# A graph network's first stages: four stages in sequence rewritten as one block that handles projections and edge lists side by side

## What was changed

The layer norm, the projections, the edge lists and the windows become one block, `front`. Nodes are handled in seven groups of up to four tiles, whose engines' streams are interleaved. Queries and keys are projected once for 512 nodes at a time; their high and low parts are stored once each, and attention loads each of the parts twice, by four DMAs for the keys and four for each row of queries, in place of one each. The edge lists are read straight from the inputs: destinations into 98 rows of 512, and windows by copies from the inputs in DRAM, with a small tile for the padded tail. The first edge of each window is compared where its row lies, and TensorE adds up the comparisons by products with a column of ones. The padded lists in DRAM, which only a fallback and the later weighted sums use, are stored without anything in the block waiting for them but its end. The splitting of the weights' table and the store of the tables move into the block of `build_adjacency`, on POOL and SP.

```diff
-def layernorm_relu(nc, name, x, h, sq):
...
-def attention_inputs(nc, c, x_dram, qW, kW, vW, xh_dram, q_dram, k_dram, v_dram):
...
-def edge_lists(nc, c, src, dst, weight, src_pad, dst_pad, dst_ext, w_pad, src_cols, dst_cols, w_cols, same_dram, win_dram, first_row):
...
-def adjacency_windows(nc, c, win_dram, first_row, tables, tables_dram, overflow):
...
+FRONT_GROUPS = [(t, min(4, T - t)) for t in range(0, T, 4)]
+ROWS = NBLK
+STARTS = BLK * PHASES // P
...
+def front(nc, c, x_dram, qW, kW, vW, src, dst, weight, xh_dram, qk_dram, v_dram, src_pad, dst_pad, src_cols, dst_cols, w_cols,
+          same_dram, win_dram, tables, overflow):
...
+        parts = sb("parts", [D, 2, 2, NP], F16)
...
+        first, limit, below = sb("first", [ROWS, STARTS], F32), sb("limit", [P, LIMITS], F16), sb("below", [ROWS, STARTS, LIMITS], F16)
+        zero_rows, far_rows = sb("zero_rows", [PAD_ROWS, P], I32), sb("far_rows", [PAD_ROWS, P], I32)
...
+        @block.sync
+        def _(sp):
+            sp.wait_ge(pads_made, PADS_DST)
+            sp.dma_start(dst_i[0:OWN_ROWS, 1:1 + BLK], blocks(dst)).then_inc(dst_loaded, 16)
...
+            for n, edge_list in enumerate(lists):
+                sp.dma_start(tail[n:n + 1, 0:E - TAIL], flat(edge_list[TAIL:E])).then_inc(tail_loaded, 16)
+            by_phase = win_dram.rearrange("(c j) l p -> j l c p", j=PHASES)
+            whole = [len(range(j, TAIL_ROW, PHASES)) for j in range(PHASES)]
+            for n, edge_list in enumerate(lists):
+                for j in range(PHASES):
+                    at = j * P // PHASES
+                    sp.dma_start(by_phase[j, n, 0:whole[j], :], edge_list[at:at + whole[j] * P].rearrange("(c p) -> c p", p=P)).then_inc(windowed, 16)
+            sp.wait_ge(tail_loaded, 48)
+            for j in range(PHASES):
+                at, rows = j * P // PHASES + whole[j] * P - TAIL, WROWS // PHASES - whole[j]
+                sp.dma_start(by_phase[j, :, whole[j]:whole[j] + rows, :],
+                             tail[:, at:at + rows * P].rearrange("l (c p) -> l c p", p=P)).then_inc(windowed, 16)
+            sp.dma_start(dst_i[1:OWN_ROWS + 1, 0:1], dst[BLK - 1:OWN_ROWS * BLK].rearrange("(q e) -> q e", e=1)[0:(OWN_ROWS - 1) * BLK + 1:BLK, :],
...
+            for g in range(0, G, 2):
+                last = min(g + 1, G - 1)
+                tiles, nodes = slice(tiles_before(g), tiles_to(last)), slice(cols(g).start, cols(last).stop)
+                sp.wait_ge(lo_made, 2 * last + 2)
+                sp.dma_start(qk_dram[:, :, nodes], parts[:, :, :, nodes].rearrange("p i a n -> p (i a) n")).then_inc(stored, 16)
+                sp.wait_ge(v_kept, last + 1)
...
+            for n, (dram, tile) in enumerate(((src_cols, src_t), (dst_cols, dst_t), (w_cols, w_t))):
...
+            add(0)
             pool.wait_ge(row_ready, 1)
+            pool.wait_ge(windowed, 16 * PHASES * 4)
             for u in range(GT):
                 for w in range(WIN):
                     nc.gpsimd.indirect_dma_start(edges[:, u, w, :, :].rearrange("p l e -> p (l e)"), None, win_dram.rearrange("r l p -> r (l p)"),
+                                                 bass.IndirectOffsetOnAxis(ap=row_i[:, u, w:w + 1], axis=0)).then_inc(gathered[u], 16)
+            for g in range(1, 4):
+                add(g)
+            for u in range(GT):
+                lanes(u)
+            for g in range(4, G):
+                add(g)
+            pool.wait_ge(rows_loaded, 64)
+            nc.gpsimd.tensor_copy(src_f[:, :], src_i[:, :]).then_inc(cast, 1)
+            nc.gpsimd.tensor_scalar(dst_f[:, :], dst_i[:, 1:1 + BLK], float(NP - 1), None, ALU.min).then_inc(cast, 1)
...
+            def queries_and_keys(g):
+                pe.wait_ge(copied, g + 1)
+                for i, (bank, made) in enumerate(((q_ps, q_made), (k_ps, k_made))):
+                    if g >= 1:
+                        pe.wait_ge(lo_made, 2 * g - 1 + i)
+                    nc.tensor.matmul(bank[0:D, 0:width(g)], w_in[i][:, :], hT[:, g % 2, 0:width(g)], start=True, stop=True).then_inc(made, 1)
...
+            for m in range(STARTS):
+                pe.wait_ge(compared, m + 1)
+                for n in range(2 * GT):
+                    at = n // GT + n % GT * P
+                    mm = nc.tensor.matmul(counts[:, n:n + 1], below[:, m, at:at + P], c.ones16[0:ROWS, :],
+                                          start=m == n == 0, stop=m == STARTS - 1, skip_group_check=True)
+            mm.then_inc(counted, 1)
+            for s in range(G + 1):
+                if s == 1:
+                    pe.wait_ge(w_loaded, 48)
+                if s >= 1:
+                    queries_and_keys(s - 1)
+                if s < G:
+                    turn(s)
+                if s >= 1:
+                    values(s - 1)
+                if s == 1:
+                    pe.wait_ge(over_kept, 1)
+                    nc.tensor.matmul(over_ps, c.ones[:, :], any_over[:, :], start=True, stop=True).then_inc(over_summed, 1)
+                if s == 5:
+                    pe.wait_ge(lanes_ready, 1)
+                    turn_table(lane_f, 0, edge_ps[1], lanes_turned)
+                    pe.wait_ge(keys_ready, 1)
+                    turn_table(key_f, 0, edge_ps[2], keys_turned)
+                    turn_table(weight_f, 0, edge_ps[3], weights_turned)
+                if s == 6:
...
+            def keep_high(g):
+                for i, (bank, made) in enumerate(((q_ps, q_made), (k_ps, k_made))):
+                    act.wait_ge(made, g + 1)
+                    nc.scalar.activation(parts[:, i, 0, cols(g)], bank[0:D, 0:width(g)], ACT.Copy).then_inc(hi_made, 1)
...
+            for s in range(G + 1):
+                if s < G:
+                    normalise(s)
+                if s + 1 < G:
+                    root(s + 1)
+                if s >= 1:
+                    keep_high(s - 1)
+                if s < G:
+                    copy_turned(s)
+                if s >= 1:
+                    keep_values(s - 1)
+                if s == 6:
...
+            def find_windows():
+                dve.wait_ge(counted, 1)
+                then_wait(nc.vector.tensor_scalar(begin[:, :], counts[:, 0:GT], -1.0, 0.0, ALU.add, ALU.max),
+                          nc.vector.tensor_scalar(end[:, :], counts[:, GT:2 * GT], -1.0, 0.0, ALU.add, ALU.max))
+                then_wait(*[nc.vector.tensor_scalar(row_f[:, :, w], begin[:, :], float(PHASES * w), float(WROWS - 1), ALU.add, ALU.min)
+                            for w in range(WIN)])
+                nc.vector.tensor_copy(row_i[:, :, :], row_f[:, :, :]).then_inc(row_ready, 1)
+                then_wait(nc.vector.tensor_tensor(over[:, :], end[:, :], begin[:, :], ALU.subtract))
+                then_wait(nc.vector.tensor_scalar(over[:, :], over[:, :], float(PHASES * WIN), None, ALU.is_ge))
+                nc.vector.tensor_reduce(any_over[:, :], over[:, :], AX.X, ALU.add).then_inc(over_kept, 1)
...
+            def keys(u):
+                dve.wait_ge(gathered[u], 16 * WIN)
+                nc.vector.tensor_scalar(lane_i[:, u, :, :], edges[:, u, :, 1, :], P - 1, None, ALU.bitwise_and).then_inc(lanes_cut, 1)
+                then_wait(nc.vector.tensor_scalar(tile_i[:, u, :, :], edges[:, u, :, 1, :], 7, None, ALU.logical_shift_right))
+                then_wait(nc.vector.tensor_copy(tile_f[:, u, :, :], tile_i[:, u, :, :]),
+                          nc.vector.tensor_copy(key_f[:, u, :, :], edges[:, u, :, 0, :]))
+                then_wait(nc.vector.scalar_tensor_tensor(key_f[:, u, :, :], key_f[:, u, :, :], float(T), tile_f[:, u, :, :], ALU.mult, ALU.add))
+                nc.vector.tensor_scalar(key_f[:, u, :, :], key_f[:, u, :, :], offset[:, u:u + 1], None, ALU.add).then_inc(keys_ready, 1)
...
+            nc.vector.memset(eps[:, :], 1e-5).then_inc(eps_made, 1)
+            then_wait(nc.vector.tensor_scalar(limit[:, :], c.iota16[:, 0:LIMITS], float(GROUP), None, ALU.mult))
+            dve.wait_ge(dst_loaded, 32)
+            then_wait(nc.vector.tensor_copy(first[:, :], dst_i[:, 1:1 + BLK:P // PHASES]))
+            for m in range(STARTS):
+                nc.vector.tensor_scalar(below[:, m, :], limit[0:ROWS, :], first[:, m:m + 1], None, ALU.is_gt).then_inc(compared, 1)
+            measure(0)
...
+            for s in range(G + 1):
+                if s + 1 < G:
+                    measure(s + 1)
+                if s >= 1:
+                    keep_low(s - 1)
+                if s + 1 < G:
+                    scale_up(s + 1)
+                if s == 1:
+                    find_same()
+                if s == 2:
+                    scale_weights()
+                if s == 4:
+                    keys(0)
+                if s == 5:
+                    keys(1)
+                if s == 6:
+                    keep_weights(0, edge_ps[3])
+            keep_weights(1, edge_ps[2])
...
+        def _(pool):
+            nc.gpsimd.tensor_copy(weight16[:, :], tables[:, 3, :]).then_inc(split, 1)
```

(194 more changed lines are left out.)

390 lines of the change are left out of this document (101 added, 289 removed).

## The computation

```python
def reference(x, src, dst, edge_weight, qW, kW, vW, ...):      # N=3125 nodes, D=96, E=50000 edges sorted by dst
    h = relu(layernorm(x))
    # attention over the edges, 4 heads of 24 features
    q, k, v = h[src] @ qW, h[dst] @ kW, h[dst] @ vW
    e = exp(clip(sum_over_head(q * k), -10, 10))
    res = segment_sum(e / (segment_sum(e, src)[src] + 1e-8) * v, src)
    x = x + h + res
    # two pooling layers: rows are gathered by src, their maximum taken by dst
    x = x + sage_pool(relu(layernorm(x)), src, dst, ...)
    # a weighted sum over the edges (edge_weight), then 16 steps of propagation
    x = x + segment_sum((relu(layernorm(x)) @ G)[dst] * edge_weight, src) + bias
    return x + propagate(relu(layernorm(x)), src, dst, steps=16)
```

## The kernel as it stood

| | before |
|---|---|
| time, median of 3 runs | 2945.32 us (2943.74 to 2948.89) |
| time of the profiled execution | 2939.18 us, span in the profile 2937.4 us |
| PE busy in the span | 2364.5 us (80%) |
| DVE, ACT, POOL busy | 1883.5, 1220.5, 1188.1 us |
| granted TensorE clock, mean | 0.888 of full speed |

### Profiler output for the unedited kernel

One profiled execution on the slowest core, in us unless ns is written; L12 is line 12 of the kernel. 1 busy time (PEld: TensorE's weight loads), 2 busy tenths in 40 slices (PEclk: granted clock), 3 DMA queues, 4 the chain that ended last, 5 costly groups with the idle time before them and its releaser, 6 DMA issues. The chain is left out here.

```text
span 2937.4 us, 66026 instructions
## 1 busy us (share of the span) xinstructions
PE 2364.5 (80%) x25735; PEld 1835.8 (62%) x25735; DVE 1883.5 (64%) x5549; ACT 1220.5 (42%) x2928; POOL 1188.1 (40%) x1508
## 2 busy tenths in 40 slices
PE   6279979999767776666666666568799999999999
PEld 5222257777545554444344444338599999999999
DVE  6489969999777777763877777551144444444444
ACT  3089968888644444443444444330121111111110
POOL 1000069999657777773777777521000000000000
PEclk9589989999888888875888888759999999999999
DMA  2300020000344444444444444419700000000000
GB/s 84 118 17 1 1 61 12 12 13 12 65 117 118 121 123 118 118 123 91 104 114 122 122 117 122 120 47 338 223 2 2 2 2 2 2 2 2 2 2 18
DMA packets 230529, 205.05 MB, mean 70 GB/s; under 512 B 170656, under 2 KB 196642, under 8 KB 229541
## 3 DMA queue, kind: packets, MB, share of 16 engines
q1 hardware_dynamic: 197778, 155.95, 19.1%
q0 software_dynamic: 27072, 42.23, 6.5%
q10 hardware_dynamic: 5364, 2.58, 0.3%
HBM read 102.75 MB, written 100.78 MB: 69 GB/s over the span
## 5 line engine op out<-in xcount | busy, mean ns | idle before, releaser
L1563 POOL DMA_INDIRECT max_row<-table,max_src_rows x784 | 746.5, 952 | 307.8 <-issue 237.4
L2121 PE MATMUL prop<-g,adj 128*128 128x192 f16 x9216 | 771.5, 247 | 7.1 <-PEq L1792 7.1
L2121 PEld LDWEIGHTS prop<-g,adj 128*128 128x128 f16 x9216 | 760.4, 98 | 14.9 <-issue 12.4
L1473 POOL TENSOR_SCALAR e<-e 128x512 f32<-128x512 f32 (+1 forms) x625 | 365.8, 604 | 276.8 <-ACT e L1461 259.6
L1487 DVE TENSOR_TENSOR e<-e,a_ps 128x1024 f32<-128x1024 f32 (+1 forms) x313 | 371.4, 1194 | 47.1 <-PE a_ps L1398 25.1
L1666 DVE TENSOR_TENSOR_SCAN max_run<-max_same,max_run,max_col 96x512 f32<-96x512 f16 x196 | 249.7, 1274 | 235.6 <-issue 218.0
L1583 PE MATMUL max_col<-ident,max_row 128*96 128x128 f32 x784 | 152.0, 327 | 292.4 <-DMA max_row<-table,max_src_rows 292.1
L2210 ACT ACTIVATE g<-prop_state 128x96 f16<-128x96 f32 (+1 forms) x375 | 106.0, 283 | 635.9 <-DVE prop_state L2178 635.9
L1461 ACT ACTIVATE e<-s_ps 128x512 f32<-128x512 f32 (+1 forms) x625 | 335.4, 585 | 72.8 <-PE o_ps L1410 41.0
L1653 DVE TENSOR_SCALAR max_lane_w<-iota,max_tables 128x128 f16<-128x128 f16 x1200 | 325.8, 324 | 0.0
L1593 PE MATMUL max_strip_ps<-max_key_hot,max_lane_w 128*128 128x400 f16 x1200 | 316.8, 410 | 6.7 <-DVE max_lane_w L1653 5.4
(11 more groups left out here) (257 smaller groups left out, 3045.6 us busy)
## 6 DMA issues: line engine op xcount, KB each, us to landing
weights<-max_rows_w SPq DMA_DIRECT2D x100, 400.0 KB
rows_dram<-max_out SPq DMA_DIRECT2D x196, 192.0 KB
ws_w<-weights SPq DMA_DIRECT2D x50, 384.0 KB, 5.1
ws_w<-weights SPq DMA_DIRECT2D x50, 288.0 KB, 4.4
max_row<-table,max_src_rows POOLq DMA_INDIRECT x784
ws_w<-weights SPq DMA_DIRECT2D x50, 128.0 KB, 2.9
q_dram<-q_st SPq DMA_DIRECT2D x25, 96.0 KB, 1.7
k_dram<-k_st SPq DMA_DIRECT2D x25, 96.0 KB, 1.9
```

The lines of the kernel that those rows point to most:

```text
L1473: nc.gpsimd.tensor_scalar(e_tile(u), e_tile(u), math.exp(10.0), math.exp(-10.0), ALU.min, ALU.max).then_inc(clipped, 1)
L1563: nc.gpsimd.indirect_dma_start(row[n % RING][:, j, :], None, table_dram, bass.IndirectOffsetOnAxis(ap=src_rows[:, 4 * n + j:4 * n + j + 1] ...
L2121: return nc.tensor.matmul(sums(step, t), adj[:, k, t * P:(t + 1) * P], states[:, k, :], start=start and t % 2 == 0, stop=k == END - 1 and ...
```

## A guess before measuring

Up to 160.1 us, chains of transfers, dependent steps and engine meetings bound the kernel, except TensorE in the projections. The new block's 84 us saves about 76, less 3 taken back: 2945.3 - 73 is about 2872 us, range 2856 to 2892.

## On the chip

Change in run time: +66.4%.

| | before | after |
|---|---|---|
| time, median | 2945.5 us (2942.0 to 2948.89) | 4902.32 us (4898.24 to 4904.16) |
| profiled execution, span | 2937.4 us | 4892.6 us |
| instructions in the span | 66,026 | 91,484 |
| PE, DVE, ACT, POOL busy | 2364.5, 1883.5, 1220.5, 1188.1 us | 3734.6, 3246.1, 1216.9, 1689.1 us |

The ratio of after to before is 1.664 (95% interval 1.662 to 1.666). The forecast was 2872 us.

The account below looks back on a forecast made before the run.

Parts of the forecast that it names:

- The forecast's own way to a slower kernel: Attention: 25 rows of queries, each four DMAs of short pieces, late by 4 us cost 100 us, about 2972 us; slower 0.03.
- The sum for the rewritten block: Everything up to the building: 84 us in place of 160.1, a saving of about 76 us.
- the seven coupled steps: New block, after the first group is normalised: seven steps of about 6 us each, 42 us.
- turning tables and columns: New block, after the seven steps: 12 us to turn the last tables and columns.
- stores and the meeting: End of the new block: 5 us for stores and the engines' meeting.
- The projections' work: Queries and keys: TensorE about 14 us, a quarter of before; high and low parts about 8 us ScalarE, 10 us VectorE.
- The 3 us taken back: Behind the new block: 3 us lost to the tables' split beside the building and attention's loads in shorter pieces.
- the 25 us forecast: Start of the new block: 25 us until the first group is normalised and the window rows are known.
- the copies as running beside the projections: New block: window copies and gathers run beside the projections; no separate time given.

## Afterwards

### Why the prediction was wrong

**The main cause.** The change made the kernel 1957 us slower because its new counting of first edges says that a group of 16 nodes has more edges than its three windows hold, and two fallbacks run that did not run before: one makes the whole matrix again between the building and attention (the stretch grew from 20.0 to 923.3 us), the other does the weighted sums edge by edge (from 1738.5 to 2859.4 us). The group in question holds no node. The padding edges have the destination 4000; the old counting held the groups' upper limits to 3200, the new one goes on to 4096, so 37 windows of padding fall into the group from 4000 to 4016, where 12 are too many. With the limits of the node groups held to 3200, by one more operation in one instruction, the changed kernel took 2877.1 us, against 2946.3 us before. With the like instruction left out of the kernel before, that one took 4961.0 us, in one run. With the padding edges at 4096 in place of 4000 the changed kernel took 2878.8 us, again in one run. So it is the padding edges, counted into a group past the last node, and nothing else.

**The step that failed** is an unspoken one: that the new counting gives the same answer as the old. The forecast costed the block as work alone, and never asked what the result of its comparisons decides. It put all that stands behind the block at 3 us more than before; it took some 2026 us more. The trace of before shows no row of the fallbacks, which were not taken there; only the code shows two stages that are entered if `taken`, and that the line which held the upper limits to 3200 has no successor. Putting one padding edge through both expressions (4000 below 3200: no; 4000 below 4016: yes) would have found it. The forecast's own way to a slower kernel, each row of attention's queries arriving late, was sought in the durations of transfers and did not come. The page of the changed kernel with the limits held has this group for the scores (busy, mean ns; idle before, releaser):

```profile
L1426 PE MATMUL s_ps<-q_tile,k_all 96*128 96x128 f16 (+1 forms) x2500 | 190.7, 220 | 21.4 <-DMA v_all<-v_dram 21.4
```

Their whole idle time is one wait of 21.4 us for the first loads, against 17.1 us before; no later row of queries was waited for.

**The sum for the rewritten block was right in size, in part by luck.** 84 us were forecast up to the building in place of 160.1; it measured 89.2 us, and 89.9 with the limits held. Two errors in it partly cancel: the seven coupled steps, in which the engines normalise and project one group of nodes after the other, took 56.5 us against 42, and from the last low part to the building only 9.1 us passed, where 12 us for turning tables and columns and 5 us for stores and the meeting were forecast; part of that turning ran inside the steps. The projections' work shrank about as forecast: queries and keys took TensorE 17.3 us against 14, their high parts ScalarE 7.6 us against 8, their low parts VectorE 8.8 us against 10. The 3 us taken back measured, with the limits held, 2.0 us in the building and 4.4 us in attention's loads (from 20.0 to 24.4 us). Without the fallbacks the kernel stands at 2877.1 us, 5 us above the 2872 us forecast and inside its range. That is a finding of the mended kernel; it doesn't excuse the forecast of this one.

**One term was mis-sized inside it.** The seven coupled steps were put at 42 us. In the changed kernel the first group was normalised from 23.6 us on, close to the 25 us forecast, but the last low part ended at 80.1 us: 56.5 us. Of these VectorE stood 21.6 us for one small load that was issued behind the window copies. With the limits held, and the copies of 390 and 389 rows and the loads of 97 cut to 384 and 96 rows and rests, that wait fell to 1.9 us, the steps took 36.1 us, the first group was normalised from 15.1 us on, the building started at 60.3 us and the kernel took 2851.0 us. The forecast had counted the copies as running beside the projections, and had not asked how fast, nor what shares their queue.

### What to carry to other kernels

Before costing a change, list the branches that its values feed, and put the odd inputs (padding, groups past the last) through the old and the new expression; a fallback costs nothing in the profile until it runs, and here it cost 2025 us against 69 us gained. In a profile after, compare the instruction counts and look for lines that had no rows before, then cut the span at the same landmarks in both traces: the differences by stage, -70.9, +2.1, +903.3, +1120.9 and -0.2 us, pointed at the two fallbacks before any further run; why they ran took the code and three runs. Work put beside other work still needs its queue: look at what is issued behind a slow transfer, and who waits for it.

### What the runs showed of the hardware

In the changed kernel with the limits held, a copy in DRAM of 389 rows and loads of 97 rows moved 23 GB/s where they were under way alone, at a DMA share of 0.08 and 0.06, and one issue behind such copies took SyncE 13.1 us. With the same bytes cut into 384 and 96 rows and small rests, 16 us of the copies moved 212 GB/s at a DMA share of 0.81, and the kernel gained 22 to 26 us. The Trainium skill's page "DMA: Bandwidth & Descriptors" (section "Why a DMA increments its semaphore by 16 and not by 1") states that the number of DMA engines used is the largest up to 16 that divides the slowest dimension of both sides; by it 389 and 97 rows use one engine. The trace agrees: one engine of 16 is a share of 0.06. No run changed the copies and the loads apart.

Through the stretch in which the changed kernel makes the matrix again, 923.3 us long, the granted clock of TensorE was 0.50, its lower level of 1.2 GHz, while TensorE was busy for 308.3 us in scattered products; VectorE with 708.4 us busy was the busiest engine there.
